# A two-layer graph network on one core: the degree-times-bias term of both edge stages as one block-diagonal bf16 product per group

### What is the reference?

```python
def _scatter_mean(x_t, src, dst, n):
    msgs = x_t[src]
    agg = jax.ops.segment_sum(msgs, dst, num_segments=n)
    deg = jax.ops.segment_sum(jnp.ones_like(dst, dtype=x_t.dtype), dst, num_segments=n)
    return agg / jnp.clip(deg, 1.0)[:, None]
x_t = x0 @ W1 + b1                                        # layer 1
x = jax.nn.relu(_layer_norm(_scatter_mean(x_t, src, dst, n), g1, be1))
x_t = x @ W2 + b2                                         # layer 2
x = jax.nn.relu(_layer_norm(x + _scatter_mean(x_t, src, dst, n), g2, be2))
x = x @ Wo + bo + x0
# then a layer norm, an MLP on (x, mean of edge_attr by destination, u)
# with a batch norm over all nodes, and a last layer norm
```

### What was edited?

The six rows of a group (two bf16 parts of the degree times three bf16 parts of the bias) become 24 rows, six for each of the four tiles. The right-hand side is 24 x 512 and block-diagonal: each row holds its bias part in its own tile's 128 columns and zeros elsewhere. One bf16 product of 24 x 128 by 24 x 512 therefore writes the degree term of all four tiles, with the four f32 tile products added onto it. The degrees are kept in memory by group and loaded in one transfer of 24 rows of 128 in place of two; the bias rows are built by VectorE in the prologue with masks, and the twelve small transfers that spread them are gone. The same is done in stage b.

```diff
-    deg_s = nc.dram_tensor("degree_by_slot", [2, EP], bf16).ap()
+    DR = 6 * TG
+    deg_s = nc.dram_tensor("degree_by_group", [GROUPS, 6, GE], bf16).ap()
-        b1_rows = sb("b1_rows", [6, D], bf16)
+        b1_rows = sb("b1_rows", [DR, TG, D], bf16)
...
+            def store_degrees(eng, k):
+                eng.dma_start(deg_s[:, k, :].rearrange("g (h n) -> g h n", h=2), deg_parts[:, k % 2, :]
+                              ).then_inc(deg_kept, 16)
...
-                    for k in range(2):
-                        sp.dma_start(deg_s[k:k + 1, :].rearrange("o (q n) -> (o q) n", n=2 * P),
-                                     deg_parts[:, k, :]).then_inc(deg_kept, 16)
+                    for k in range(3):
+                        store_degrees(sp, k)
...
+                    act.wait_ge(parts_ok, 1)
+                    for k in range(3, 6):
+                        store_degrees(act, k)
...
+                    for rest, rows in zip(b_all, (b1_rows, b2_rows)):
                         for k in range(3):
-                            step(dve.tensor_copy(parts[:, k, :], row[:, :]))
-                            last = dve.tensor_tensor(row[:, :], row[:, :], parts[:, k, :], ALU.subtract)
-                            step(last)
+                            step(dve.tensor_copy(b_part[:, :], rest[:, :]))
+                            if k == 0:
+                                step(dve.tensor_scalar(b_own[:, :], b_part[:, :], part_is[:, 0:1], None, ALU.mult))
+                            else:
+                                step(dve.scalar_tensor_tensor(b_own[:, :], b_part[:, :], part_is[:, k:k + 1],
+                                                              b_own[:, :], ALU.mult, ALU.add))
+                            if k < 2:
+                                step(dve.tensor_tensor(rest[:, :], rest[:, :], b_part[:, :], ALU.subtract))
+                        for j in range(TG):
+                            last = dve.tensor_scalar(rows[:, j, :], b_own[:, :], tile_is[:, j:j + 1], None, ALU.mult)
+                        step(last)
...
+        def load_degrees(sp, degr, more_in, n, b):
+            sp.dma_start(degr[b][:, :], deg_s[bass.ds(n, 1), :, :].rearrange("o d (j n) -> (o d j) n", n=P)
+                         ).then_inc(more_in[b], 16)
...
-            degr = tb("degr", [6, GE], bf16)
+            degr = tb("degr", [DR, P], bf16)
-                        for k in range(2):
-                            sp.dma_start(degr[b][3 * k:3 * k + 3, :], deg_s[k:k + 1, bass.ds(n * GE, GE)]
-                                         .to_broadcast([3, GE])).then_inc(more_in[b], 16)
+                        load_degrees(sp, degr, more_in, n, b)
-                    for to, parts in ((b1_rows, b_parts[0]), (b2_rows, b_parts[1])):
-                        for k in range(6):
-                            sp.dma_start(to[k:k + 1, :], parts[:, k % 3, :]).then_inc(b_spread, 16)
...
+                        pe.matmul(psZ[b % 2][:, :], degr[b][:, :], b1_rows[:, :, :].rearrange("k t d -> k (t d)"),
+                                  start=True, stop=False)
                         for j in range(TG):
-                            o = psZ[b % 2][:, j * D:(j + 1) * D]
-                            pe.matmul(o, aT[b][:, j * P:(j + 1) * P], w1[:, :], start=True, stop=False)
-                            last = pe.matmul(o, degr[b][:, j * P:(j + 1) * P], b1_rows[:, :], start=False,
-                                             stop=True)
+                            last = pe.matmul(psZ[b % 2][:, j * D:(j + 1) * D], aT[b][:, j * P:(j + 1) * P],
+                                             w1[:, :], start=False, stop=(j == TG - 1))
                         last.then_inc(z_done, 1)
...
-                    pe.wait_ge(b_spread, 16 * 12)
```

More of the change, by code:

```diff
@@ L121, in build_gnn @@
         wo = sb("wo", [P, D])
-        b1_rows = sb("b1_rows", [6, D], bf16)
-        b2_rows = sb("b2_rows", [6, D], bf16)
+        b1_rows = sb("b1_rows", [DR, TG, D], bf16)
+        b2_rows = sb("b2_rows", [DR, TG, D], bf16)
         g1_bc = sb("g1_bc", [P, D])
@@ L160, in build_gnn @@
         fill_ye = fills.enter_context(nc.sbuf_tensor("fill_ye", [P, FILL_R, YW], f32))
-        b_parts = [fills.enter_context(nc.sbuf_tensor(f"b_parts{k}", [1, 3, D], bf16)) for k in range(2)]
-        b_spread = sem("biases_spread")
         deg_parts = fills.enter_context(nc.sbuf_tensor("deg_parts", [TQ, 2, 2 * P], bf16))
@@ L205, in build_gnn @@
             deg = tb("deg", [TQ, 2 * P])
-            b_row = [tb(f"b_row{k}", [1, D]) for k in range(2)]
+            b_all = [tb(f"b_all{k}", [DR, D]) for k in range(2)]
+            b_part = tb("b_part", [DR, D], bf16)
+            b_own = tb("b_own", [DR, D])
+            part_is = tb("part_is", [DR, 3])
+            tile_is = tb("tile_is", [DR, TG])
+            part_ok = sem("bias_part_marks_ready")
             early_in = sem("first_weights_loaded")
@@ L253, in build_gnn @@
             first_weights = [
-                (b_row[0][:, :], line(b1)), (b_row[1][:, :], line(b2)), (wo[:, :], Wo), (bo_bc[:, :], bcast(bo)),
+                (b_all[0][:, :], line(b1).to_broadcast([DR, D])),
+                (b_all[1][:, :], line(b2).to_broadcast([DR, D])), (wo[:, :], Wo), (bo_bc[:, :], bcast(bo)),
                 (g2_col[:, :], col(g2)), (be2_col[:, :], col(be2)),
@@ L311, in _ @@
                                        base=0, pattern=[[-1, P]], channel_multiplier=1).then_inc(ident_ok, 1)
+                    pool.memset(part_is[:, :], 1.0).then_inc(zeroed, 1)
+                    pool.wait_ge(zeroed, 2)
+                    pool.affine_select(out=part_is[:, :], in_=part_is[:, :], compare_op=ALU.is_ge, fill=0.0,
+                                       base=0, pattern=[[-2 * TG, 3]], channel_multiplier=1).then_inc(zeroed, 1)
+                    pool.wait_ge(zeroed, 3)
+                    pool.affine_select(out=part_is[:, :], in_=part_is[:, :], compare_op=ALU.is_ge, fill=0.0,
+                                       base=2 * TG - 1, pattern=[[2 * TG, 3]], channel_multiplier=-1
+                                       ).then_inc(part_ok, 1)
                     pool.wait_ge(first_ok, 1)
@@ L404, in _ @@
                                       ALU.mult).then_inc(c_norm, 1)
-                    for row, parts in zip(b_row, b_parts):
-                        for k in range(3):
-                            step(dve.tensor_copy(parts[:, k, :], row[:, :]))
-                            last = dve.tensor_tensor(row[:, :], row[:, :], parts[:, k, :], ALU.subtract)
-                            step(last)
+                    dve.wait_ge(ident_ok, 1)
+                    step(dve.tensor_reduce(tile_is[:, :], ident[0:DR, 0:DR].rearrange("p (m j) -> p j m", j=TG),
+                                           mybir.AxisListType.X, ALU.add))
+                    dve.wait_ge(part_ok, 1)
+                    for rest, rows in zip(b_all, (b1_rows, b2_rows)):
+                        for k in range(3):
+                            step(dve.tensor_copy(b_part[:, :], rest[:, :]))
[9 more added lines that the diff above has]
+                        step(last)
                     dve.wait_ge(idx_loaded, 16 * 12)
@@ L694, in _ @@
                         rows(*unit(n))
-                    sp.wait_ge(deg_kept, 32)
+                    sp.wait_ge(deg_kept, 16 * 6)
                     for n in range(3):
                         more_rows(*unit(n))
-                    for to, parts in ((b1_rows, b_parts[0]), (b2_rows, b_parts[1])):
-                        for k in range(6):
-                            sp.dma_start(to[k:k + 1, :], parts[:, k % 3, :]).then_inc(b_spread, 16)
                     pipeline(sp, GROUPS, body)
@@ L731, in product @@
                         pe.wait_ge(aT_done, n + 1)
-                        pe.wait_ge(more_in[b], 32 * f)
+                        pe.wait_ge(more_in[b], 16 * f)
                         wait(pe, n_done, n - 1)
+                        pe.matmul(psZ[b % 2][:, :], degr[b][:, :], b1_rows[:, :, :].rearrange("k t d -> k (t d)"),
+                                  start=True, stop=False)
                         for j in range(TG):
-                            o = psZ[b % 2][:, j * D:(j + 1) * D]
-                            pe.matmul(o, aT[b][:, j * P:(j + 1) * P], w1[:, :], start=True, stop=False)
-                            last = pe.matmul(o, degr[b][:, j * P:(j + 1) * P], b1_rows[:, :], start=False,
-                                             stop=True)
+                            last = pe.matmul(psZ[b % 2][:, j * D:(j + 1) * D], aT[b][:, j * P:(j + 1) * P],
+                                             w1[:, :], start=False, stop=(j == TG - 1))
                         last.then_inc(z_done, 1)
@@ L974, in sums @@
                     def sums(n, b, f):
-                        pe.wait_ge(more_in[b], 64 * f + (16 if is_last(n) else 0))
+                        pe.wait_ge(more_in[b], 48 * f + (16 if is_last(n) else 0))
```

(8 more changed lines are left out.)

### Where does the old version spend its time?

The page is one execution under the profiler, slowest core; times in us unless marked ns, Lnnn a source line. Parts: engine busy times, 40 slices in busy tenths (PEclk is TensorE's granted clock), DMA queues, the critical chain, the costliest instruction groups (busy, mean ns, idle before and its releaser), DMA issues. The chain is left out here.

```text
span 1674.1 us, 37733 instructions
## 1 busy us (share of the span) xinstructions
PE 1395.7 (83%) x9169; PEld 1230.2 (73%) x9169; DVE 1266.5 (76%) x4825; ACT 1114.2 (67%) x3112; POOL 704.2 (42%) x687
## 2 busy tenths in 40 slices
PE   1788887668888788888846888869999999999998
PEld 0555565457766676677745766759999999999998
DVE  4677776546567756757738999939999999999997
ACT  0344443646666756757637999917888888888887
POOL 2777776067677767767750000002222222222221
PEclk9999999997889958969967999969999999999999
DMA  2788888254444434434319999734444444444441
GB/s 63 251 286 306 300 300 287 63 142 127 123 130 131 131 102 128 135 119 130 109 51 380 345 348 348 263 128 172 175 177 177 176 176 176 176 176 176 176 177 60
DMA packets 185176, 309.58 MB, mean 185 GB/s; under 512 B 48236, under 2 KB 116708, under 8 KB 182162
## 3 DMA queue, kind: packets, MB, share of 16 engines
q1 hardware_dynamic: 150508, 239.02, 41.8%
q0 software_dynamic: 21952, 43.39, 8.7%
q10 hardware_dynamic: 12666, 26.61, 4.1%
HBM read 207.79 MB, written 106.16 MB: 188 GB/s over the span
## 5 line engine op out<-in xcount | busy, mean ns | idle before, releaser
L1492 POOL TENSOR_TENSOR hb_d<-F_d,c_bc 128x640 f32<-128x640 f32 (+1 forms) x79 | 121.4, 1537 | 664.4 <-DVE F_d L1606 664.4
L507 POOL DMA_INDIRECT xg_b<-x_by_slot,idx_b x196 | 187.7, 958 | 134.1 <-ACT idx_b L499 67.4
L507 POOL DMA_INDIRECT xg_a<-in_x,idx_a x196 | 195.5, 997 | 72.5 <-issue 56.1
L519 POOL DMA_INDIRECT y_e_by_node<-ye_b,pidx_b x196 | 195.5, 997 | 65.9 <-issue 63.8
L1552 ACT ACTIVATE aH_d<-psH_d,bn_shift,bn_scale 128x320 f32<-128x320 f32 x314 | 182.4, 614 | 60.9 <-ACT o_d L1575 36.8
L1336 PE MATMUL psG<-H_c 128*128 128x225 f32 (+1 forms) x782 | 171.2, 366 | 57.3 <-ACT H_c L1307 57.3
L1336 PEld LDWEIGHTS psG<-H_c 128*128 128x128 f32 (+1 forms) x782 | 143.9, 192 | 84.6 <-ACT H_c L1307 55.2
L1534 PE MATMUL psO_d<-v,aH_d 128*128 128x128 f32 x1564 | 193.7, 279 | 1.1 <-ACT aH_d L1552 1.1
L1534 PEld LDWEIGHTS psO_d<-v,aH_d 128*128 128x128 f32 x1564 | 189.0, 191 | 1.6 <-issue 1.2
L1575 ACT ACTIVATE o_d<-v_d,nmr_d,r_d 128x128 f32<-128x128 f32 x391 | 159.3, 482 | 40.9 <-DVE nmr_d L1648 40.9
L1307 ACT ACTIVATE H_c<-H_c,h_s,h_r 128x128 f32<-128x128 f32 x391 | 158.5, 481 | 0.0
(11 more groups left out here) (221 smaller groups left out, 3879.3 us busy)
## 6 DMA issues: line engine op xcount, KB each, us to landing
y_e_by_node<-fill_ye SPq DMA_DIRECT2D x23, 1904.0 KB
F_c<-y_e_by_node SPq DMA_DIRECT2D x78, 560.0 KB, 4.9
F_d<-y_e_by_node SPq DMA_DIRECT2D x78, 560.0 KB, 4.0
xb_c<-in_x SPq DMA_DIRECT2D x78, 320.0 KB, 3.7
xb_d<-in_x SPq DMA_DIRECT2D x78, 320.0 KB, 2.8
out<-o_d ACTq DMA_DIRECT2D x78, 320.0 KB, 2.2
x_by_slot<-x_a SPq DMA_DIRECT2D x49, 256.0 KB, 5.6
x1r_b<-x_by_slot SPq DMA_DIRECT2D x49, 256.0 KB
```

What stands on the lines that cost most here:

```text
L507: pool.indirect_dma_start(rows[b][:, j, :], None, table, bass.IndirectOffsetOnAxis(ap=idx[b][:, j:j + 1], axis=0)).then_inc(gat[b], 16)
L519: pool.indirect_dma_start(table, bass.IndirectOffsetOnAxis(ap=idx[b][:, j:j + 1], axis=0), rows[b][:, j, :], None, bounds_check=top, oob_i ...
L1492: pool.tensor_tensor(hb[b][0:pr, 0:rr, :], F[b][0:pr, 0:rr, 0:D], bc(c2_bc[0:pr, :], pr, rr), ALU.add).then_inc(hb_done, 1)
```

### How fast was the old version?

| what | value |
|---|---|
| time, median of 3 | 1690.41 us (1680.52 to 1698.42) |
| the profiled execution: time, span | 1676.21 us, 1674.1 us |
| PE busy, share of the span | 1395.7 us, 83% |
| DVE busy | 1266.5 us, 76% |
| ACT busy | 1114.2 us, 67% |
| POOL busy (issuing gathers and scatters) | 704.2 us, 42% |
| mean granted TensorE clock | 0.929 |

### Faster or slower?

Faster: a run takes 2.5% less time than it did.

The changed kernel took 1648.8 us (median of 4 runs, 1644.9 to 1650.5) against 1694.4 us for the kernel before in the same comparison: a ratio of 0.975, 95% interval 0.971 to 0.980. It is 2.5% faster, 45.6 us by these medians. Its runs also lie closer together: 5.5 us from lowest to highest, where those of the kernel before spread over 21 us. The kernel before was timed again in the later comparisons, and its median over all 38 of its executions is 1684.9 us. By that the change is worth about 36 us, so some 9 of the 45.6 us may be the luck of a sample of four.

What follows compares the result with a forecast made beforehand. GpSimd was taken to pace both edge stages. Gains of 13 us from stage b's slips, 3 from the stage ends and 1 from the dropped transfers sum to 17 us: likeliest 1673 us, range 1655 to 1692.

Steps and rivals of the forecast that it cites:

- GpSimd sets the pace of both edge stages: Stages a and b: GpSimd's four gathers or scatters cost 5.1 us a group in a, eight cost 10.2 us in b.
- In stage a the saving buys nothing but its last few groups: Stage a: GpSimd never falls behind, 70 issues at 1.29 us filling the 90 us window; only the last groups gain.
- all that the prologue gave: Prologue: the twelve spreading transfers of 7.57 us vanish, but gathers run on beside them, so 1 us is gained.
- 0.9 us a group leaves TensorE: TensorE, stage b: four tiles save 1.1 us, the 512-column product gives about 0.25 back; roughly 43 us over 49 groups.
- The slips of stage b are worth at most 20 us, of which 13 are won: Stage b: ending GpSimd's slips is worth some 4% of 510 us, about 20 us at most, 13 taken.
- The ends of the two stages give another 3 us: Ends of stages a and b: a further gain of 3 us.
- The gain of one execution is the gain of the median: Whole kernel: not stated in the prediction, which sums its gains to 17 us and gives 1673 us as likeliest time.
- Less work between waits would hold TensorE at its lower clock and cost 10 us: Stage b: f32 passes double, the loop passes 10.2 us, 10 us lost, 1700 us; slower by over 1% given 0.08.

### Why was the prediction wrong?

The main cause of the outcome: in stage b GpSimd issues eight gathers and scatters a group at a pace of 10.3 us, and a loop between TensorE and ScalarE that makes the gathers' indices sometimes fell behind it. The change took 1.2 us a group out of that loop at TensorE's lower clock (3.60 to 2.40 us) and 0.9 us at the higher (2.21 to 1.31 us). GpSimd's waits beyond the 0.30 us that stand before every issue fell from 35.8 to 7.7 us in the profiled executions; they are called slips below. With stage b alone put back to one bf16 product behind each f32 tile the kernel took 1678.9 us, a ratio of 0.998 to the kernel before. With stage a alone put back it took 1652.4 us, a ratio of 0.983.

- *GpSimd sets the pace of both edge stages.* Right. Stage b less the slips is 508.3 us before and after the change, and with the bias product removed altogether the kernel took 1649.4 us, against 1648.8 us with it.
- *In stage a the saving buys nothing but its last few groups.* Right, and even these gave nothing that can be told: TensorE's busy time in 90 us of the stage fell from 77 to 57 us, and stage b began at 333.4 in place of 334.2 us. That difference also holds all that the prologue gave, for which the prediction had 1 us.
- *0.9 us a group leaves TensorE.* Right at the higher clock, from whose rows it was read, and 1.2 us at the lower. What the saving consists of was not said. The bf16 columns of a group are 512 in both kernels, and with four bf16 products of 128 columns, all ahead of the f32 tiles, the kernel took 1646.3 us and the group's product the same 2.40 us. The saving is that bf16 and f32 no longer alternate: at the lower clock an f32 tile with its bf16 product behind it takes 0.94 us, an f32 tile alone 0.47, and a bf16 product among others 0.13.
- *The slips of stage b are worth at most 20 us, of which 13 are won.* This step failed, and it made the forecast time too high. The bound was close for the middle of the stage: the two windows it was read from hold 9.4 us of slips in 200 us, and the whole middle, from 380 us to the last wait, 22.9 us. But only two thirds of the bound were taken as won, without a reason, and all 22.9 us were: the changed kernel has no slip there.
- *The ends of the two stages give another 3 us.* Too little: the slips near the start of stage b fell from 6.8 to 4.6 us and the wait near its end from 6.2 to 3.1 us, 5.3 us together. Other profiles show 2.5 to 5.5 us at the end with the short loop, so part of this can be spread. In sum the slips gave 28 us where the prediction had 16 for them and the ends.
- *The gain of one execution is the gain of the median.* This was assumed in silence and is the second failure. The profiled execution took 1676 us and the median was 1690 us (1694 with a fourth execution); the prediction read its gain from the former and took it off the latter. Even with 28 us it would have come to 1662 us, some 13 us too high. In a second profile, of an execution of 1684.4 us, the slips were 45.2 us: the slower of the two executions has more to win. The runs' spread fell from 21 to 5.5 us with the change, which fits, but no execution as slow as the median of 1690 us was profiled.
- *Less work between waits would hold TensorE at its lower clock and cost 10 us.* It didn't happen with this change. Over the whole run the mean granted clock did read lower, 0.86 in place of 0.929, but the readings differ in stage a (1.00 and 0.58), where the matmuls take the same time in both traces. In stage b the stretches at 0.50 over 20 us disappeared. They came back when four redundant bf16 products were added to each group of stage b, and that kernel took 1720.5 us. The way is not absurd, though: with the bias product removed, so with the least work, three turns of the loop took 14 us with the clock at 0.50 in part of them; they stood alone and cost nothing.

One thing is open. At the lower clock throughout, 1.2 us less makes a turn of the loop about 13.6 us (14.8 - 1.2), still above 10.3. So the shorter loop pays mainly because long turns no longer follow one another. The kernel before has runs of two or three turns of 13 to 15 us in both of its profiles, and so has the one with stage b put back. The changed kernel and those with stage a put back or four products ahead have none from 380 to 760 us, and the one without the bias product has only the single ones. What starts such a stretch was not tried.

### What carries over to other kernels?

When an engine paces a stage, sum its waits beyond the ordinary gap over the whole stage, start and end included: that sum is the bound on what a shorter feeding loop can win, and once the loop is shorter than the pace on average, most of the sum may go. If the median lies well above the profiled run, profile the kernel again before pricing a change, as the missing time may be more of the same waits. Where TensorE's time is in the loop that limits, put small bf16 products together in front of the f32 ones in place of one behind each f32 tile; one product or four of the same columns made no difference here.

### What did the runs show of the hardware?

- A bf16 product between f32 tiles costs more than one among others. In stage b at the lower clock, a tile with its bf16 product behind it takes 0.94 us (603.14 to 604.08 in the kernel before), an f32 tile alone 0.47 us (531.83 to 533.70 for four, after). Four bf16 products of 128 columns in a row, ahead of all f32 tiles, take 0.53 us to the first f32 product (570.44 to 570.97), 0.13 us each, as much as one of 512 columns (531.30 to 531.83). TensorE's weight loads show 0.22 us idle ahead of each bf16 one that stands between f32 tiles (44.0 us in sum over the 196 of stage a).
- In a row, products of 512 bf16 columns start 0.22 us apart at the higher clock: in the kernel with five of them, four take 0.87 us from 515.02 to 515.89 us. The Trainium skill, TensorE: Matmul & The Clock Gate, section "Wait — 56ns, not 53.3ns?", gives 215.7 ns for this and 426.7 ns at 1.2 GHz; the trace agrees with the first, and the four from 673.61 to 675.29 us (0.42 us each) agree with the second.
- The granted clock of a window can mislead. In stage a it reads 1.00 before and 0.58 after, and yet four transposes take 1.11 us in both traces, while four took 1.06 us in stage b at 612.60 us, where the reading is 0.50. The Trainium skill, TensorE: Matmul & The Clock Gate, section "Seeing it yourself", warns that the trace events of the clock gate "have been observed to be unreliable"; the trace agrees as far as these readings go, and the durations decide.
- TensorE can stay at its lower clock while it is busy. In the kernel before it was busy 17.9 of 20 us from 600 us on with the clock at 0.50 all the while, and the clock was higher again after 620 us.
